# A linear-attention stage between two expert FFNs: fetched rows added two steps ahead instead of three, the mixture's weight load moved behind a store, idle TensorE products at the stage's head

**Profiler page.** How to read it: one execution, slowest core, us unless ns; L and a number is a source line. 1 busy time by engine, 2 the same in 40 slices (tenths; PEclk the granted TensorE clock), 3 DMA queues, 4 the chain that set the end, 5 groups by cost and what they waited for, 6 DMA issues and landing times. The chain is left out here.

```text
span 802.0 us, 10255 instructions
## 1 busy us (share of the span) xinstructions
PE 568.8 (71%) x2934; PEld 426.2 (53%) x2934; DVE 372.2 (46%) x1082; ACT 267.0 (33%) x665; POOL 415.0 (52%) x461
## 2 busy tenths in 40 slices
PE   4985699995057999987349999533356888778760
PEld 4644487874034677766237777423345666545330
DVE  4567144442127799745822212087571333225442
ACT  5751144442023575643013423233203444322100
POOL 5113577770577775101057776442017777627775
PEclk9997599999555999985559989855556999989885
DMA  7150834354811121000011132172002343623222
GB/s 219 54 174 9 257 99 104 106 91 68 246 42 47 35 56 38 14 27 27 0 34 47 53 53 47 45 207 69 27 0 66 106 112 100 92 61 79 79 79 65
DMA packets 81616, 62.84 MB, mean 78 GB/s; under 512 B 9398, under 2 KB 73915, under 8 KB 81564
## 3 DMA queue, kind: packets, MB, share of 16 engines
q1 hardware_dynamic: 69852, 38.18, 16.4%
q0 software_dynamic: 11712, 24.01, 14.2%
HBM read 36.59 MB, written 25.56 MB: 77 GB/s over the span
## 5 line engine op out<-in xcount | busy, mean ns | idle before, releaser
L748 POOL DMA_INDIRECT ffn_rows<-norm_rows,core_gather_id x158 | 152.6, 966 | 90.4 <-issue 40.2
L775 PE MATMUL ffn_gu_ps<-core_gate_up,ffn_rows_t 128*128 x316 | 93.7, 421 | 31.9 <-issue 17.1
L846 DVE TENSOR_TENSOR ffn_hid<-ffn_gate,ffn_gu_ps 128x256 f32<-128x256 f32 x80 | 33.5, 418 | 152.5 <-ACT ffn_gate L818 152.5
L775 PEld LDWEIGHTS ffn_gu_ps<-core_gate_up,ffn_rows_t 128*128 128x128 f32 x316 | 56.7, 200 | 53.2 <-issue 48.4
L282 POOL DMA_INDIRECT attn_back<-ffn_out_rows,core_back_slot x64 | 64.2, 1003 | 38.1 <-POOLq L165 19.7
L282 POOL DMA_INDIRECT last_back<-ffn_out_rows,core_back_slot x64 | 60.4, 944 | 36.1 <-issue 19.2
L818 ACT ACTIVATE ffn_gate<-ffn_gu_ps 128x256 f32<-128x256 f32 x80 | 30.5, 381 | 84.1 <-PE ffn_gu_ps L775 84.0
L1411 POOL DMA_INDIRECT moe_rows<-moe_rows,core_gather_id x40 | 38.4, 959 | 25.7 <-SPq L1388 13.8
L1482 ACT ACTIVATE moe_hid<-moe_hid_ps,core_b 128x320 f32<-128x320 f32 x64 | 33.4, 527 | 53.9 <-PE moe_hid_ps L1455 53.3
L811 ACT ACTIVATE ffn_rows_t<-ffn_t_ps 128x256 f32<-128x256 f32 x80 | 30.2, 377 | 63.2 <-PE ffn_t_ps L764 63.0
L792 PE MATMUL ffn_out_ps<-core_down,ffn_hid_t 128*128 x316 | 49.6, 281 | 0.1
(11 more groups left out here) (196 smaller groups left out, 1201.5 us busy)
## 6 DMA issues: line engine op xcount, KB each, us to landing
ffn_out_rows<-ffn_out SPq DMA_DIRECT2D x78, 128.0 KB, 1.9
norm_rows<-front_norm SPq DMA_DIRECT2D x16, 256.0 KB, 2.4
moe_pairs<-core_zero SPq DMA_DIRECT2D x4, 1024.0 KB
core_moe_w<-in_w SPq DMA_DIRECT2D x16, 256.0 KB, 6.2
front_pair<-moe_pairs SPq DMA_DIRECT2D x8, 512.0 KB, 4.6
ffn_rows<-norm_rows,core_gather_id POOLq DMA_INDIRECT x158, 2.6
core_x<-in_x SPq DMA_DIRECT2D x8, 256.0 KB, 5.2
core_gate_up<-in_gate_up SPq DMA_DIRECT2D x1, 2048.0 KB, 8.4
```

Source lines behind the costliest of these rows:

```text
L748: pool.indirect_dma_start(out=rows[i % ring][:, h, :], out_offset=None, in_=core.norm_rows, in_offset=bass.IndirectOffsetOnAxis(ap=core.ga ...
L775: last = nc.tensor.matmul(gu_ps[q % 2][:, h, :], rows_t[q % 2][:, h * P:(h + 1) * P], core.gate_up[:, expert[2 * q + h], :], start=True, s ...
L846: nc.vector.tensor_tensor(hid[q % 2][:, 0:width(q), :], gate[q % 2][:, 0:width(q), :], gu_ps[q % 2][:, 0:width(q), FFN_HID:], ALU.mult).th ...
```

**Old kernel.**

| What | Value |
|---|---|
| time, median of 3 | 803.65 us |
| the profiled execution's own time | 803.78 us |
| its span | 802.0 us |
| PE busy | 568.8 us (71%) |
| DVE busy | 372.2 us (46%) |
| ACT busy | 267.0 us (33%) |
| POOL busy | 415.0 us (52%) |
| attention's fetches (`attn_back`), from 200.7 to 306.3 us, issue to landing min/median/max | 2.4/2.6/6.3 us |
| `core_moe_w<-in_w`, 16 transfers of 256 KB | 6.2 us each to landing |
| chip clock granted to TensorE, 215 to 240 us / 270 to 350 us | 0.50 / 1.00 |

**Computes.**

```python
x = x + 0.5 * ffn(layernorm(x))           # 16 experts, top 2, and a shared FFN
r = layernorm(x)
a = r + attention(rmsnorm(r) * norm1)     # the change acts here
m = moe(rmsnorm(a) * norm2)               # 8 experts, top 2, capacity 640
x = x + a + m
x = x + 0.5 * ffn(layernorm(x))

def attention(x):                         # 16 heads of 8, chunks of 64 tokens
    q, k = phi(rope(x @ Wq + bq)), phi(rope(x @ Wk + bk))   # phi = elu + 1
    v, g = x @ Wv + bv, sigmoid(x @ Wg + bg)
    for each chunk:                       # causal by chunk
        S += k.T @ v;  Z += k.sum()
        out = g * (q @ S) / (q @ Z + 1e-6)
    return out @ Wo + bo
```

**Change tried.** Three things are changed in `attention`, with what the order of the engines needs for them. VectorE adds, measures and scales each tile one iteration later (tile i+2 in iteration i); the loops begin one iteration later, GpSimd's power for `rms2` moves from i-3 to i-2, with a part of the fetches issued ahead of it, and ScalarE makes `r1` after it has copied out the queries. The load of the mixture's weights is issued behind the first store of `r2`. TensorE multiplies ones by a constant 36 times, twice, at the head of the stage, into `num_ps`, where nothing reads the products.

```diff
+WARM_STEPS, WARM_PRODUCTS = 2, 36
-ATTENTION_AHEAD = (3, 5, 5, 7, 8, 8, 8, 8)
+ATTENTION_AHEAD = (4, 5, 6, 7, 8, 8, 8, 8)
...
-    first, end = -4, S + 6
+    first, end = -3, S + 6
...
         @block.sync
         def _(sp):
-            load(sp)
             for j in range(S):
                 sp.wait_ge(sig["r2_ready"], j + 1)
                 sp.dma_start(rows[j], r2[j % 2][:]).then_inc(r2_stored[j % 2], 16)
+                if j == 0:
+                    load(sp)
...
             for i in range(first, end):          # GpSimd
-                j = i - 3
+                if within(i + 2):
+                    back.gather_until(pool, 2 * BATCH * (i + 3) + 2)
+                j = i - 2
                 if within(j):
                     pool.wait_ge(sig["sums_ready"], j + 1)
...
                 j = i + 2
                 if within(j):
-                    back.gather_until(pool, 2 * BATCH * (j + 1) + ATTENTION_AHEAD[min(j, len(ATTENTION_AHEAD) - 1)])
+                    back.gather_until(pool, 2 * BATCH * (j + 1) + ATTENTION_AHEAD[j])
...
     # ScalarE: this block stood ahead of the r2 activations of tile i - 2
     # and now stands behind copy_out(q_t[:], "q_t", i)
                 j = i + 2
                 if within(j):
                     act.wait_ge(sig["rms1_ready"], j + 1)
                     if j >= 5:
                         ring.await_emptied(act, "wo", j - 5)
                     for b in range(BATCH):
                         last = nc.scalar.activation(r1[j % 5][:, b, :], core.x[:, b, j, :], ACT.Identity,
                                                     bias=offset[j % 2][:, b:b + 1], scale=root_pair[j % 2][:, 0, b:b + 1])
                     last.then_inc(sig["r1_ready"], 1)
...
                 if within(i + 1):                # VectorE
                     rotary(i + 1, 0)
-                if within(i + 3):
-                    back.add(nc, vec, core.x[:, :, i + 3, :], i + 3)
+                if within(i + 2):
+                    back.add(nc, vec, core.x[:, :, i + 2, :], i + 2)
                 if within(i):
                     state_after(i, 0)
-                if within(i + 3):
-                    measure(i + 3)
                 if within(i + 2):
-                    residual_scale(i + 2)
+                    measure(i + 2)
+                if within(i + 1):
+                    residual_scale(i + 1)
...
+            def keep_warm(j):                    # TensorE
+                pe.wait_ge(sig["stats_ready"], j + 1)
+                for _ in range(WARM_PRODUCTS):
+                    nc.tensor.matmul(num_ps[:, 0, 0:P], core.ones16[:], core.const16[:, 0:P], start=True, stop=True, skip_group_check=True)
...
                 if within(i + 1):
+                    if i + 1 < WARM_STEPS:
+                        keep_warm(i + 1)
                     pe.wait_ge(sig["r1_ready"], i + 2)
                     turn("r1_t", i + 1, lambda b: r1[(i + 1) % 5][:, b, :])
```

More of the change, by code:

```diff
@@ L1073, in _ @@
                     last.then_inc(sig["sums_ready"], 1)
[L1074 to L1084, removed]
                 j = i - 2
@@ L1104, in _ @@
                     copy_out(q_t[:], "q_t", i)
+                j = i + 2
+                if within(j):
+                    act.wait_ge(sig["rms1_ready"], j + 1)
+                    if j >= 5:
+                        ring.await_emptied(act, "wo", j - 5)
+                    for b in range(BATCH):
+                        last = nc.scalar.activation(r1[j % 5][:, b, :], core.x[:, b, j, :], ACT.Identity,
+                                                    bias=offset[j % 2][:, b:b + 1], scale=root_pair[j % 2][:, 0, b:b + 1])
+                    last.then_inc(sig["r1_ready"], 1)
                 if within(i + 2):
```

**Forecast.** The prediction took attention's head to be bound by the fetches VectorE waits for; order 12.1, load 3.4 and clock 2.0, less 1.5 for mid-stage fetches, gave 16.0 us saved: 787.6 us, range 781 to 797 us.

**After the run.** Change in run time: +2.9%.

The changed kernel takes 827.33 us in the median (822.68 to 833.67), the kernel before beside it 803.8 us: the ratio is 1.0291, with a 95% interval of 1.0252 to 1.0329. It is slower by 23.5 us, where 16 us less were forecast. In the profiled execution the span is 827.2 us, against 802.0 us before, so the traces differ by 25.2 us.

A forecast was written before the change was run, and what follows sets the result against it.

The forecast's parts named there:

- Later steps should keep TensorE's pace.: In attention's later steps, eight fetches at 1.25 us and the powers take GpSimd some 13.3 us, under the step's 14.05.
- The strongest way to the other side: Attention's steps: GpSimd's waits add to its 13.3 us, TensorE waits, 16.5 us a step, 805 us; chance of slower 0.04.
- The clock: Attention's head, phi 0 to phi 1 (18.03 us, TensorE at 0.50): idle products in waits may bring back 2 us.
- Phi of tile 0 was to come 12.1 us earlier by the order: Attention's head: with the add one iteration later, phi of tile 0 waits only for tile 1's add, gaining 12.1 us.
- The load's 3.4 us: Attention's head: the first add started 3.4 us late because of the weights' transfers; moving the load gains that back.
- 1.5 us for it in mid-stage: Attention's mid-stage: an estimated 1.5 us taken off the gain for fetches that now meet the weights' 4 MB.

**Why the prediction was wrong.**

The main cause of the measured outcome is the lead of two, with VectorE's add and statistics at the end of an iteration. It ties the transposes of one tile to those of the next by a chain through all four engines, 18.9 us long where TensorE's part of it ran at full clock and 21.0 to 23.8 us elsewhere, while TensorE's own work filled 14.05 us of a step. With the new order alone, the load and the products left as they were, the kernel took 833.06 us against 804.27 us (ratio 1.0354), and TensorE waited for the normalized tile in each of the five steps looked at, 17.1 us in all. With the add and the statistics moved some 10 us forward in the iteration, and the fetches with them, the kernel took 806.79 us and that wait was gone.

Point by point:

- **"Later steps should keep TensorE's pace."** This is the step that failed. The prediction held the 13.3 us that GpSimd needs per tile against the 14.05 us of a step, found room, and put the later steps' loss at nothing. But that compares the busy times of engines, and a step is bound by a chain of dependencies too. With a lead of three the statistics of tiles 5 to 7 were ready 14.5 to 14.7 us before TensorE transposed the tile, and `r1` was begun 8.0 to 8.2 us before; TensorE waited for it not once from 253 to 353 us. With a lead of two 4.3 to 5.2 us were left from the statistics to the transposes, just what power, offset and `r1` take, and TensorE waited 2.05 to 4.67 us in each of five steps. VectorE reaches the statistics only behind `core_a`, the heads, phi, the rotary embedding and the add, 10.3 us in a row that begin with TensorE's output projection, itself queued behind the last transposes. The trace of the kernel before held these durations: VectorE's stretch from `core_a` to the statistics took 10.2 to 10.6 us there too. The five steps from phi of tile 1 to phi of tile 6 grew from 14.1 to 21.4 us on average, 36.6 us in all; the last, with no tile left to wait for, took 14.4 us.
- **The strongest way to the other side was named, and undersized.** The prediction told of TensorE waiting in each step with 16.5 us a step and 805 us, and gave slower a chance of 0.04. That TensorE waits in each step was right, but the waits were put down to GpSimd alone, and VectorE's 10.3 us and the clock were left out. GpSimd's fetches were not what bound: one turn of the chain, from 331.14 to 352.68 us, had no fetch in it at all, GpSimd stood idle for 7.40 us before its power, and the turn still took 21.5 us.
- **The clock** was booked as a gain of 2 us at the head, by the idle products. The step from phi of tile 0 to phi of tile 1 took 17.3 us instead of 18.0, so 0.7 us of it came; with the lead of three kept and only the load and the products changed, it took 15.7 us. In mid-stage the clock became a loss: the granted clock of 262 to 358 us was 0.78, with stretches at 0.50 (1.2 GHz) after waits of 3.4 to 4.7 us, where before it had stayed at 1.00 (2.4 GHz) from 270 to 350 us. With the 36 idle products in all eight steps the same window had 0.91 and the kernel took 818.1 us, a ratio of 1.0179 instead of 1.0291: at least some 9 us of the loss hung on the clock. How much more did is not measured, since a clock of 0.91 is still short of 1.00. The Trainium skill, "TensorE: Matmul & The Clock Gate", section "HAM oscillation — how this bites in real kernels", describes a loop in which every wait for a DMA lets the clock fall, so that each next round starts cold. Here the waits are for ScalarE, and the trace agrees for four of the five: after those the transposes ran at half clock, 1.97 us for eight of them, and after the wait of 2.05 us they took 1.10 us at full clock.
- **Phi of tile 0 was to come 12.1 us earlier by the order.** The add of tile 1 did come alone ahead of it, but with the new order alone phi of tile 0 came only 5.8 us earlier, and 7.9 us nearer to the first add, which came 2.1 us later in that run. With the load moved as well it came 11.3 us earlier, not the 15.5 us that the order and the load were to give together. The missing part is on ScalarE, which works in order: VectorE waited 7.06 us for ScalarE's exponential and relu, which stood behind `r1` of tile 1 and the copies that follow it, and that `r1` itself had waited 6.82 us for GpSimd's offset. Nor would the gain have lasted. With the adds taken out of the circle and the lead kept at two, phi of tile 0 came at 237.34 us, 12.9 us earlier than before, and phi of tile 7 at 353.27 us, 0.7 us later; the kernel took 806.79 us against 804.27 us. Part of that is three middle steps of 15.6 us against 14.1. The larger part was lost between phi 0 and phi 2, 41.3 us against 32.1, in waits of VectorE for the fetches of tile 3 (3.7 us) and of TensorE for VectorE behind them (3.6 us), and at a clock of 0.50 from 240 to 260 us. How much of this the fetches alone took was not measured.
- **The load's 3.4 us, and 1.5 us for it in mid-stage.** The gain was about right: the first add came at 212.44 us instead of 215.42. With the lead of three kept and only the load and the idle products changed, the kernel took 799.69 us against 804.27 us (ratio 0.9948). The 4 MB crossed the middle of the stage at 293 and 268 GB/s while TensorE stayed busy 9.75 and 9.84 of 10 us at a clock of 1.00, so no large price of them is seen there: one step took 0.7 us more. How the 4.6 us divide between the load and the products was not tried.

The sums close. Against the kernel before, the order alone costs 28.8 us and the rest alone gives 4.6 us, together +24.2 us against a measured +23.5 us. In the traces, the head gives 11.3 us, and seven steps of 138.9 us instead of 102.3 us take 36.6 us more, which leaves 25.3 us against 25.2 us between the spans.

The Trainium skill, "Perfetto Trace Analysis", section "Optimization Strategy", advises to follow a gap on the engine that should be saturated back over its semaphores. Here that walk, done on the changed kernel, goes from TensorE to ScalarE, GpSimd, VectorE and back to TensorE.

**What to carry to other kernels.**

A tile of lead less in a software pipeline is not priced by the busy times of its engines. Walk from the use of a tile in one iteration, through every in-order queue that its successor must pass, to the same use in the next, and add up the durations; if the sum is over the step, the lead holds back the loop in every step, while what it saves at the head is saved once. Count the clock in as well: a TensorE that was busy without a break has a full clock to lose when waits are put into each step.

**What the runs showed of the hardware beyond that.**

- In the changed kernel, four waits of TensorE of 3.42 to 4.67 us were each followed by a stretch at a granted clock of 0.50, and the eight instructions of transposes behind three of them took 1.97 us. A wait of 2.05 us was not: the clock was 1.00 from 306 to 328 us, and the same eight instructions took 1.10 us.
- Transfers at 293 GB/s, with a DMA share of 1.01, beside GpSimd's fetches and a busy TensorE did not stretch the step from phi 2 to phi 3 with the lead of three: it took 13.97 us, as long as in the kernel before. The next one took 14.88 us, 0.7 us more than before, and in it VectorE waited 0.72 us for a fetch.
